# Tables, context mean and parameters of layer 2 are loaded and made beside the experts of layer 1

### What is the reference?

```python
# layer 1, ffn: 6 experts (256 -> 512 -> 256), all computed, mixed by a top-2 gate
h = gelu(einsum('bsd,edh->ebsh', x, W1) + b1)
out = einsum('ebsd,bse->bsd', einsum('ebsh,ehd->ebsd', h, W2) + b2, combine)
x = layernorm(x + out)
# layer 2, attn: diagonal complex state space over 512 steps, 64 states
step = exp(log_step); A = -exp(log_A_real) + 1j * A_imag; A_bar = exp(A * step)
B_bar = ((A_bar - 1) / A)[:, None] * B
state[t] = A_bar * state[t-1] + u[t] @ B_bar.T
y = real(state @ C.T) + D * u
x = layernorm(x + y)
# layer 2, xattn: a product of x, and one row per batch from the context's mean
x = layernorm(x + x @ W[:, :256].T + mean(ctx, axis=1) @ W[:, 256:].T + b)
# layer 2, ffn: base product plus one of 8 low-rank experts, picked per batch by mean and variance
losses = (m2 @ inv_var.T - 2 * m1 @ (disc_mu * inv_var).T + sum(disc_mu**2 * inv_var)) / 256
x = layernorm(x + x @ base_W.T + base_b + chosen_expert(x))
```

### What was edited?

The parameters of layer 2's attn and xattn, those of its ffn that don't depend on the choice of expert, and the context are loaded by SP inside the experts stage. POOL adds the 13 context row tiles of each batch there to one tile (`sums`), with two buffers for the rows. ACT and DVE make the tables there: DVE's steps are cut in pieces by `yield`, one piece after the adds of each turn from turn 2 on; ACT does its Exp at turn 2 and its Exp and Sin at turn 5. The transposes of B and C join the stage that transposes x. The xattn stage has one product with ones per batch and half instead of 13, takes these first, and makes the means in one DVE instruction. The diff, cut:

```diff
+class Ahead:
...
+    def state_loads(self):
+        w, NS = self.w, self.NS
+        la, ai = w["L2_attn_log_A_real"].rearrange("(n o) -> n o", o=1), w["L2_attn_A_imag"].rearrange("(n o) -> n o", o=1)
+        return [(self.lar[0:NS], la), (self.lar[NS:P], la), (self.aim[0:NS], ai), (self.aim[NS:P], ai), (self.ls[:], spread_over(w["L2_attn_log_step"])),
+                (self.b_rows[:], w["L2_attn_B"]), (self.skip[:], spread_over(w["L2_attn_D"])),
+                *[(self.c_rows[:, t], w["L2_attn_C"][t * P:(t + 1) * P]) for t in range(DT)]]
+
+    def other_loads(self):
+        w = self.w
+        by_feature = lambda v: v.rearrange("e (k p) -> p k e", p=P)
+        return [(self.wr[:], matrix(w["L2_xattn_W"])), (self.bias[:], spread_over(w["L2_xattn_b"])),
+                *[(self.mu[:, k], by_feature(w["L2_ffn_disc_mu"])[:, k]) for k in range(DT)],
+                *[(self.iv[:, k], by_feature(w["L2_ffn_disc_sigma"])[:, k]) for k in range(DT)],
+                (self.base[:], matrix(w["L2_ffn_base_W"])), (self.base_b[:], spread_over(w["L2_ffn_base_b"]))]
...
-        experts_stage(core, w1, b1, w2, b2, mix, mixT, hT, xT, total)
-
-
-def experts_stage(core, w1, b1, w2, b2, mix, mixT, hT, xT, total):
+        experts_stage(core, w1, b1, w2, b2, mix, mixT, hT, xT, total, ahead, w["ctx_1024"])
...
+        state_loads, other_loads = ahead.state_loads(), ahead.other_loads()
+
+        @block.sync
+        def _(sp):
+            with nc.allow_non_contiguous_dma("small tables, a value per partition"):
+                for to, of in state_loads:
+                    sp.dma_start(to, of).then_inc(state_loaded, 16)
+                for to, of in other_loads:
+                    sp.dma_start(to, of).then_inc(others_loaded, 16)
+            full, last = M // P, kt_rows(M, MT - 1)
+            for b in range(B):
+                if b >= 2:
+
+                    sp.wait_ge(row_sum, (MT - 1) * (b - 1))
+                sp.dma_start(ahead.rows[:, b % 2, 0:full], ctx_in[b, 0:full * P].rearrange("(t p) d -> p t d", p=P)).then_inc(rows_loaded[b % 2], 16)
+                sp.dma_start(ahead.rows[0:last, b % 2, full], ctx_in[b, full * P:M]).then_inc(rows_loaded[b % 2], 16)
+            sp.wait_ge(others_loaded, 16 * len(other_loads))
+
+        @block.gpsimd
+        def _(pool):
+            pool.memset(ahead.places[:], 1.0).then_inc(filled, 1)
+            pool.memset(ahead.ones4[:], 1.0).then_inc(filled, 1)
+            pool.wait_ge(filled, 2)
+            for b in range(B):
+                pool.wait_ge(rows_loaded[b % 2], 32 * (b // 2 + 1))
+                for t in range(1, MT):
+                    r, done = kt_rows(M, t), (MT - 1) * b + t - 1
+                    pool.wait_ge(row_sum, done)
+                    so_far = ahead.rows[0:r, b % 2, 0] if t == 1 else ahead.sums[0:r, b]
+                    pool.tensor_tensor(ahead.sums[0:r, b], so_far, ahead.rows[0:r, b % 2, t], ALU.add).then_inc(row_sum, 1)
+            pool.wait_ge(row_sum, (MT - 1) * B)
...
+                if i == EXPS_AT:
+                    act.wait_ge(state_loaded, 16 * len(state_loads))
+                    nc.scalar.activation(ahead.dt[:], ahead.ls[:], ACT.Exp).then_inc(steps_ready, 1)
+                    nc.scalar.activation(ahead.are[:], ahead.lar[:], ACT.Exp).then_inc(steps_ready, 1)
+                if i == SINES_AT:
+                    act.wait_ge(product_ready, 1)
+                    nc.scalar.activation(ahead.r[:], ahead.r[:], ACT.Exp).then_inc(sines_ready, 1)
+                    act.wait_ge(angle_ready, 1)
+                    nc.scalar.activation(ahead.sinK[:], ahead.angle[:], ACT.Sin).then_inc(sines_ready, 1)
+                    nc.scalar.activation(ahead.half[:], ahead.half[:], ACT.Sin).then_inc(sines_ready, 1)
...
+            def tables():
+
+                TWO_PI_HI, TWO_PI_MID, TWO_PI_LO = 6.28125, 0.0019350051879882812, 3.0199159819567e-07
+                dve.wait_ge(steps_ready, 2)
+                step(v.tensor_scalar(ahead.are[:], ahead.are[:], -1.0, None, ALU.mult))
+                v.tensor_tensor(ahead.r[:], ahead.are[:], ahead.dt[:], ALU.mult).then_inc(product_ready, 1)
+                yield
...
+                for k in range(ahead.K):
+                    n = 1 << k
+                    for to, a, bb, op in ((ahead.cosT, ahead.cosT, ahead.sinT, ALU.subtract), (ahead.sinT, ahead.sinT, ahead.cosT, ALU.add)):
+                        step(v.tensor_scalar(ahead.tmp[:, 0:n], bb[:, 0:n], ahead.sinK[:, k:k + 1], None, ALU.mult))
+                        step(v.scalar_tensor_tensor(out=to[:, n:2 * n], in0=a[:, 0:n], scalar=ahead.cosK[:, k:k + 1], in1=ahead.tmp[:, 0:n],
+                                                    op0=ALU.mult, op1=op))
+                    if k >= 2:
+                        yield
...
+            pieces = tables()
...
+                    if E * b + e >= EXPS_AT:
+                        next(pieces, None)
...
+            for _ in pieces:
+                pass
-def state_tables(core, w, cosT, sinT, drive, decay, inT, outP, outQ, skip, NS, K):
...
+def l2_attn(core, ahead):
...
-        state_tables(core, w, cosT, sinT, drive, decay, inT, outP, outQ, skip, NS, K)
-        product_stage(core, turned_all(core, xT))
+        product_stage(core, [*turned_all(core, xT), Job(turn_b, "act", out_of_bank(core, "act", inT[:].rearrange("p k n -> p (k n)"))),
+                             Job(turn_c(0), "dve", out_of_bank(core, "dve", outP[:])), Job(turn_c(1), "act", out_of_bank(core, "act", outQ[:]))])
...
-def l2_xattn(core, w, ctx_in):
+def l2_xattn(core, ahead):
...
             @block.tensor
             def _(pe):
 
...
+                for b in range(B):
+                    for f in range(DT):
+                        last = nc.tensor.matmul(core.bank(4)[:, DT * b + f:DT * b + f + 1], ahead.sums[:, b, f * P:(f + 1) * P], core.ones[:, 0:1], start=True, stop=True)
+                last.then_inc(sums_ready, 1)
+
                 for c in range(2 * DT):
                     for r in range(DT):
...
+                        last = nc.tensor.transpose(core.bank(c)[:, r * P:(r + 1) * P], ahead.wr[:, r, c * P:(c + 1) * P], core.ident[:])
+                    last.then_inc(weights_ready, 1)
+
                 for i in range(B * DT):
                     b, f = divmod(i, DT)
...
+                    bank = core.bank(7) if i == 0 else core.bank((i - 1) % 4)
+                    if 1 <= i <= 4:
+                        pe.wait_ge(weights_turned, i)
+                    elif i > 4:
+                        pe.wait_ge(x_turned, i - 3)
                     for t in range(TT):
...
-                for b in range(B + 1):
...
-                        pe.wait_ge(rows_loaded[b], 32)
...
+                        last = nc.tensor.transpose(bank[:, t * P:(t + 1) * P], core.x_all[:, b, t, f * P:(f + 1) * P], core.ident[:])
+                    last.then_inc(x_ready, 1)
+
+                pe.wait_ge(means_ready, 1)
+                pe.wait_ge(weights_turned, 2 * DT)
+                for j in range(2):
+                    for i in range(2):
+                        b = 2 * j + i
+                        last = accumulate(nc, core.bank(5 + j)[:, i * D:(i + 1) * D], [(mean[:, b, k], wT[:, DT + k]) for k in range(DT)])
+                    last.then_inc(pooled_ready, 1)
 
             @block.scalar
             def _(act):
...
                 for i in range(B * DT):
...
+                    act.wait_ge(x_ready, i + 1)
+                    nc.scalar.copy(xT[:, i // DT, i % DT], core.bank(7) if i == 0 else core.bank((i - 1) % 4)).then_inc(x_turned, 1)
                 act.wait_ge(x_turned, B * DT)
 
             @block.vector
             def _(dve):
                 v = nc.vector
+                dve.wait_ge(sums_ready, 1)
+                v.tensor_scalar(mean[:].rearrange("p b k n -> p (b k) n"), core.bank(4)[:, 0:B * DT].unsqueeze(2).to_broadcast([P, B * DT, P]),
+                                1.0 / M, None, ALU.mult).then_inc(means_ready, 1)
                 for c in range(2 * DT):
...
+                    dve.wait_ge(weights_ready, c + 1)
                     v.tensor_copy(wT[:, c], core.bank(c)[:, 0:D]).then_inc(weights_turned, 1)
...
+                for j in range(2):
+                    dve.wait_ge(pooled_ready, j + 1)
+                    v.tensor_tensor(pooled[:, 2 * j:2 * j + 2], by_batch(core.bank(5 + j)), ahead.bias[:].unsqueeze(1).to_broadcast([P, 2, D]), ALU.add).then_inc(pooled_held, 1)
+                dve.wait_ge(pooled_held, 2)
...
-def l2_ffn(core, w):
+def l2_ffn(core, w, ahead):
...
-        by_feature = lambda v: v.rearrange("e (k p) -> p k e", p=P)
-        with nc.allow_non_contiguous_dma("small tables of the experts' statistics"):
-            load_stage(core, [
-                *[(mu[:, k], by_feature(w["L2_ffn_disc_mu"])[:, k]) for k in range(DT)],
-                *[(iv[:, k], by_feature(w["L2_ffn_disc_sigma"])[:, k]) for k in range(DT)],
```

(168 more changed lines are left out.)

45 lines of the change are left out of this document (8 added, 37 removed).

### Where does the old version spend its time?

How to read it: one execution, slowest core, us unless ns; L and a number is a source line. 1 busy time by engine, 2 the same in 40 slices (tenths; PEclk the granted TensorE clock), 3 DMA queues, 4 the chain that set the end, 5 groups by cost and what they waited for, 6 DMA issues and landing times. The chain is left out here.

```text
span 6619.6 us, 88384 instructions
## 1 busy us (share of the span) xinstructions
PE 5002.2 (76%) x28888; PEld 2683.6 (41%) x28943; DVE 4056.9 (61%) x13657; ACT 3209.3 (48%) x4797; POOL 2490.4 (38%) x1256
## 2 busy tenths in 40 slices
PE   3888899999558677677677666599564757888877
PEld 2444533333224344444444444366442532333225
DVE  3656444454435599999999999611443456666642
ACT  1522022222134599899899888522101423555551
POOL 1000155455210488898898777500111021000000
PEclk7999999999769688777687676799777878999988
DMA  5300100000052211111011000100115314231200
GB/s 114 40 1 0 34 11 11 1 1 1 5 87 30 64 30 32 33 30 39 16 30 35 16 14 14 39 3 1 46 26 87 46 29 78 40 59 31 40 11 27
DMA packets 174714, 206.78 MB, mean 31 GB/s; under 512 B 48804, under 2 KB 156076, under 8 KB 171436
## 3 DMA queue, kind: packets, MB, share of 16 engines
q1 hardware_dynamic: 147244, 159.63, 10.7%
q10 hardware_dynamic: 27008, 41.47, 4.3%
HBM read 144.68 MB, written 55.49 MB: 30 GB/s over the span
## 5 line engine op out<-in xcount | busy, mean ns | idle before, releaser
L1281 DVE MAX8 l_candidates<-psum 128x8 f32<-128x95 f32 (+1 forms) x4352 | 886.5, 248 | 130.0 <-PE psum L1095 129.3
L1108 PE MATMUL psum<-ident,l_probs 128*128 128x128 f32 (+1 forms) x3328 | 656.4, 354 | 365.9 <-ACT l_probsT L1198 338.5
L1011 POOL TENSOR_TENSOR l_below<-l_exps,l_signs 128x1601 f32<-128x1601 f32 x256 | 801.1, 3129 | 301.2 <-ACT l_signs L1214 297.1
L1018 POOL TENSOR_TENSOR l_probs<-l_exps,l_kept_signs 128x1601 f32<-128x1601 f32 x256 | 801.7, 3132 | 1.9 <-ACT l_kept_signs L1221 1.9
L1108 PEld LDWEIGHTS psum<-ident,l_probs 128*128 128x128 f32 (+1 forms) x3328 | 505.8, 183 | 555.5 <-ACT l_probsT L1198 441.7
L3866 ACT ACTIVATE l_ring<-psum 128x512 f32<-128x512 f32 (+1 forms) x832 | 468.1, 596 | 318.5 <-PE psum L3805 317.9
L3945 DVE TENSOR_REDUCE l_maxima<-psum 128x2 f32<-128x800 f32 (+1 forms) x512 | 481.7, 986 | 159.4 <-PE psum L3771 157.7
L1969 POOL TENSOR_TENSOR l_sums<-l_sums,l_ring 128x1024 f32<-128x1024 f32 x192 | 451.0, 2349 | 284.9 <-ACT l_ring L2087 283.3
L1095 PE MATMUL psum<-l_ks,l_qs 96*128 96x512 bf16 (+1 forms) x1024 | 319.9, 454 | 264.5 <-ACT l_exps L1241 263.7
L2087 ACT ACTIVATE l_ring<-psum 128x1024 f32<-128x1024 f32 (+1 forms) x208 | 213.0, 1024 | 613.2 <-PE psum L2049 613.1
L1241 ACT ACTIVATE l_exps<-psum,l_negmax 128x1601 f32<-128x1601 f32 x256 | 408.6, 1596 | 144.5 <-DVE l_negmax L1273 142.9
(11 more groups left out here) (600 smaller groups left out, 9060.1 us busy)
## 6 DMA issues: line engine op xcount, KB each, us to landing
l_ks<-l_k_parts SPq DMA_DIRECT2D x384, 50.0 KB, 2.0
l_ks<-l_k_parts SPq DMA_DIRECT2D x96, 200.1 KB, 7.0
l_k_parts<-l_parts SPq DMA_DIRECT2D x144, 128.0 KB
l_ks<-l_k_parts ACTq DMA_DIRECT2D x54, 256.0 KB, 9.1
l_q_parts<-l_parts SPq DMA_DIRECT2D x96, 128.0 KB
l_ctx_rows<-ctx_dram SPq DMA_DIRECT2D x8, 1536.0 KB
l_qs<-l_q_parts ACTq DMA_DIRECT2D x36, 256.0 KB, 17.5
l_v_kept<-l_v SPq DMA_DIRECT2D x4, 1872.0 KB, 6.4
```

The lines of the kernel that those rows point to most:

```text
L1011: pool.tensor_tensor(best.below[:, 0:M], best.exps[:, n % EXPS], bufs.signs[:], ALU.mult).then_inc(below_ready, 1)
L1018: pool.tensor_tensor(best.probs[:, n % 2], best.exps[:, n % EXPS], bufs.kept_signs[:], ALU.mult).then_inc(probs_ready, 1)
L1108: last = t_.transpose(core.psum[0:r, 4 * BANK + j * P:4 * BANK + (j + 1) * P], best.probs[:, n % 2, (kt + j) * P:(kt + j) * P + r], core.i ...
L1281: vec.max(bufs.candidates[:, n % 2, i * BEST:(i + 1) * BEST], core.psum[:, c:c + w]).then_inc(segment_step, 1)
```

### How long did it take before?

| what | before |
|---|---|
| median of 3 runs | 6620.37 us (6613.4 to 6620.59) |
| profiled execution, its own time | 6621.26 us |
| its span | 6619.6 us |
| busy PE / PEld | 5002.2 us (76%) / 2683.6 us (41%) |
| busy DVE | 4056.9 us (61%) |
| busy ACT | 3209.3 us (48%) |
| busy POOL | 2490.4 us (38%) |
| mean granted TensorE clock | 0.838 of full speed |
| HBM traffic | 144.68 MB read, 55.49 MB written |

### What did the forecast say?

The prediction took three serial stretches of layer 2 to be bound by waits, and the experts stage by PE alone. Removing 32, 44 and 6 us gives 82; less 2 us allowed, 80 us less: 6540 us, range 6526 to 6557.

### Faster or slower?

The edit saved 1.4% of the run time.

The changed kernel takes 6525.52 us (median of 4 runs, 6520.27 to 6531.64), the kernel before 6616.89 us (median of 4): a ratio of 0.9861, 95% interval 0.9849 to 0.9873, so 84 to 100 us less.

What follows compares the result with a forecast made beforehand.

Steps and rivals of the forecast that it cites:

- PE alone bounds the experts stage: Experts stage: PE busy 100 of 100 us at full clock, other engines little or not, so added work should cost little.
- The 2 us set aside for it: Experts stage: 2 us allowed for table loads on ACT and for pieces that fall beside a norm.
- The tables' stretch: First stretch, last norm before the tables to the transposes of x: 34.8 us, of which about 32 us go.
- The second stretch is bound by waits and not by throughput: Norm's end to the products, 63.9 us: held, like the other two serial stretches of layer 2, to be wait-bound.
- The second stretch falls from 63.9 to about 20 us, so 44 us go: Norm to products: ones products 3.4, transposes 6.6, context's part 4 or up to twice that, stage changes and add 3 us stay.
- The third stretch: From 4851.9 to 4858.9, 7.1 us: 1 us stays and 6 us go.
- Nothing else moves: Rest of the kernel: the forecast counted only the three stretches, 82 us, and the 2 us allowance.
- The way to the other side: Experts stage: granted clock falls from 1.00 to 0.80, its 340 us grow by 85, time about 6625 us; given little, slower 0.01.

### Why was the prediction right in kind and too small in size?

The main cause of the measured gain: about 87 us of serial work and waits between the experts of layer 1 and the end of layer 2 went away, and the work that replaced them fitted beside PE in the experts stage. From the experts' start to the end of layer 2 the kernel takes 618.8 us before and 531.4 us with the change in one pair of profiles, 618.7 and 531.6 in another. The largest part, 48.7 us, is the stretch in which the context was loaded and summed on PE. The forecast was a gain of 80 us, 6540 us, with a low bound of 6526; the median was 6525.5, a gain of 91 us (84 to 100). Of the 11 us between forecast and median about 7 are in the stretches below. The other 4 are left over by difference and lie outside these stretches, in code that is the same in both kernels and whose length differs by more than that from profile to profile; measured a second time, the two medians were 85 us apart.

- *PE alone bounds the experts stage, and loads, tables and adds fit beside it: right.* DVE, ACT and POOL got 18, 7 and 35 us more work there, and PE stayed busy 20.00 of every 20 us after the first window, as long as it had products. The 2 us set aside for it were not needed in one pair of profiles (343.7 us both times). In the other the stage was 2.1 us longer, with a granted clock of 0.89 in its first 20 us. It was 343.7 us in all six profiles that had 1.00 there, with the transfers, the adds and the tables in or out, and 345.2 us at 0.92 with the transfers and adds left out. So the length follows that clock and not the transfers and adds.
- *The tables' stretch loses 32 us: right.* From norm to norm the first sublayer lost 31.7 and 32.7 us in two pairs of profiles; with the tables put back it took 85.2 us again instead of 53.2.
- *The second stretch is bound by waits and not by throughput: wrong.* This was the premise for all three stretches. Here PE was busy 54.0 of 63.9 us, and with the rows already on the chip it was still busy 54.0 of 56.4 us. The waits were 8.0 us for the weights ahead of the sum and little inside it. The size forecast for the gain didn't suffer, because it was the old length less what stays.
- *The second stretch falls from 63.9 to about 20 us, so 44 us go: this step failed, by 4 to 5 us.* It fell to 15.2 us (16.0 in a second profile), so 48.7 us (47.8) went. The mis-sized term is what stays. Its parts were nearly right: 16 narrow records took 3.5 us where 3.4 were given, 40 transposes 6.4 where 6.6 were, the context's part 3.6 where 4 were, stage changes and the last add 1.8 where 3 were. These parts as given add up to 17 us, and to 21 with the context's part doubled for a low clock; "about 20" took in most of that doubling. The doubling was real before the change: its four groups of four records took 2.05 to 2.07 us each, 8.2 us in all, at the lower clock. With the change the same 16 records took 3.6 us at the full clock.
- *The third stretch loses 6 us: right*, 6.5 and 6.8 us. A change of stage leaves PE 0.54 us behind the norm here, not 1 us.
- *Nothing else moves: nearly right.* Products and norm of the second sublayer got 0.5 to 1.3 us shorter; the x products took 14.05 us instead of 16.71, as PE entered them at the full clock. The other differences are of the size of the spread of unchanged code: layer 3 took between 1656.0 and 1666.6 us in eight profiles whose layer 3 is the same, and in the second pair 1659.6 us before and 1659.9 with the change.
- *The way to the other side, a lower clock for the whole experts stage from the new activity: didn't happen.* The clock was 1.00 from the second window on in every profile, up to the last microsecond, in which the norm runs.

Why the second stretch was so long can be said from three runs. With the sum and its loads put back in the changed kernel the stretch was 59.4 us and the time 6566.6 us. With the sum on PE but the rows already on the chip it was 56.4 us, so the transfers cost at most 2.9 us. With 12 of 13 tiles left out of the sum and all transfers kept it was 32.4 us. The one-column products were the cost (40.6 us for 208 records). They start 0.11 us apart at full clock and 0.21 us at the lower level, where most of them ran, so by estimate some 17 of the 40.6 us are the lower clock and 23 the records themselves. The transfers stood behind them: they cost little while PE sums, and appear as waits of 1.2, 3.4 and 1.8 us when it doesn't. The change takes away both at once, which is why it gets 48.7 us, 9.7 more than the two alone (31.5 us for a sum of one tile, 7.5 us for weights and rows on the chip): 6.3 us of the difference are those waits, and 3.7 us the context's part, done in one group at the full clock.

### What carries over to other kernels?

A stage that one engine bounds without a gap is a good place for the loads and the short dependent steps of later stages. Here the steps were cut into pieces between that engine's hand-overs; no run shows what uncut steps would have cost. When a serial stretch holds both transfers and the compute that hides them, removing one exposes the other, so price them together. Look at how busy the engine is before you call a stretch bound by waits: this one was 54 of 64 us compute. And add up the terms you wrote down: an allowance for a low clock that is read from the old order of work need not hold in the new one.

### What did the runs show of the hardware?

A full row of busy PE did not mean a full clock. In the kernel before PE is busy 14.17 of 14.17 us with one-column products and what lies between them, and the granted clock there is 0.50, the 1.2 GHz level. It fell to that after 4 us of such products at full clock. Four records of 256 columns between them took 2.05 us; in the changed kernel, behind 3.5 us of one-column products and 6.4 us of transposes, sixteen took 3.62 us, and the clock had gone up during the transposes. The records' spacing shows the level: 0.11 or 0.21 us for one column, 0.22 or 0.43 us for 256. That the one-column products are what brought the clock down isn't shown: with 12 of 13 row tiles left out of the sum and PE idle for half of the stretch (busy 15.8 of 32.4 us), the clock over the stretch was 0.61, so mostly at the lower level too.

At the start of the experts stage the clock came up late in one profile of the changed kernel (0.89 over 20 us, the stage 2.1 us longer) and was full in the other (1.00), from the same program with much the same idle time of PE just before it (1.15 and 1.51 us). The Trainium skill, "TensorE: Matmul & The Clock Gate", section "What's actually happening", says that the point where the clock rises is variable from run to run of one kernel; the two profiles agree.

ACT loaded its tables 13 times in the changed experts stage and 8 times before, at 1.28 us for each load. In the changed kernel's timeline, ACT alone, the load for the first Exp starts at 4363.79 and the Exp at 4365.08:

```profile
4363.08 0.69 ACT L3037 ACTIVATE l_hT<-psum,l_b 128x512 f32<-128x512 f32 x1 [1.03 <-PE psum L266]
4363.79 1.28 ACT L3042 ACT_TABLE_LOAD   x1
4365.08 0.20 ACT L3042 ACTIVATE l_dt<-l_ls 128x1 f32<-128x1 f32 x1
```

The Trainium skill, "ScalarE: Activation LUTs", section "What ACT_TABLE_LOAD costs", gives about 1283 ns for the load, which the trace confirms, and about 2.66 us for the whole switch with a drain. Here the Exp began 1.29 us after the load began, and the load began 0.02 us after the end of the Gelu before it (4363.77), so the switch cost 1.3 us; the measurement decides.
